# Edge attention over three layers: the end of a layer in smaller sub-blocks, with the clears of the head moved

### Which function is being tuned?

```python
def layer(nf, ef, src, dst, W_ni, W_nj, W_fij, W_node, attn, bias):
    f_out = (nf @ W_ni)[src] + (nf @ W_nj)[dst] + ef @ W_fij + bias
    f_out = leaky_relu(f_out, 0.2).reshape(-1, H, D)
    e = einsum('ehd,hd->eh', f_out, attn)
    a = exp(e - segment_max(e, dst)[dst])
    a = a / segment_sum(a, dst)[dst]
    m = (nf @ W_node).reshape(-1, H, D)[src] * a[:, :, None]
    return segment_sum(m, dst).mean(axis=1), f_out.mean(axis=1)
h = relu(layernorm(x))
for l in range(3): h, ef = layer(h, ef, ...)
return x + h
```

### What was edited?

The last 10 groups are cut into sub-blocks of 2 groups instead of 4 (8, 8, 8, 8 and 6 columns), so a layer has 53 sub-blocks instead of 51. The stage with filling matmuls begins 4 groups earlier (`END` is group 188). From group 194 on PE takes one group through all its steps before the next, with 2 and 4 fillings in between. After the bulk, 4 of the first 8 node gathers stay ahead of the scatter to `fix_tab`, the other 4 come behind it. In the head the clears wait until `nf_tab` is written, and GpSimd may be 20 groups ahead instead of 16. The last store of `ef_new` comes behind the last stores of sums. The diff, cut:

```diff
-LEAD0 = 16
+LEAD0 = 20
+ZEARLY = 4
-KEEP_WARM = 3
+KEEP_WARM = 4
+FILL_TURN = 2
+FILL_EDGES = 4
...
-    NB = -(-T // SB)
+    SUB = ([range(g, g + GB) for g in range(0, NG - 10, GB)]
+           + [range(g, g + 2) for g in range(NG - 10, NG, 2)])
+    NB = len(SUB)
...
-        END = NG - 10
+        END = NG - 14
+        TIGHT = NG - 8
...
-                    if l < L - 1:
-                        store_ef(q0 + NS - 1)
                     for b in range(SUBS * (NS - 1) + 1, NB):
                         store_u(k0 + b)
                     if l < L - 1:
+                        store_ef(q0 + NS - 1)
                         load_ef(q0 + NS)
...
-                    gather_z(0)
+                    gather_z(0, part_cols[0][:ZEARLY])
                     eng.wait_ge(fix_clear, 16 * -(-NCOL * UR // FIXW))
                     eng.wait_ge(j, l * JS + JS)
                     eng.indirect_dma_start(fix_tab[:, :],
...
                                            ).then_inc(u_fixed, 16)
+                    gather_z(0, part_cols[0][ZEARLY:])
                     for a in range(1, NPART):
-                        gather_z(a)
+                        gather_z(a, part_cols[a])
...
                     warm(END, WARM_UP)
-                    for g in range(END, NG - 1):
+                    for g in range(END, TIGHT):
                         turn(g)
                         scores(g - 1)
                         edges(g)
-                        if g < NG - 2:
-                            warm(g + 1, KEEP_WARM)
+                        warm(g + 1, KEEP_WARM)
+                    turn(TIGHT)
+                    scores(TIGHT - 1)
+                    edges(TIGHT)
+                    scores(TIGHT)
+                    for g in range(TIGHT + 1, NG - 2):
+                        turn(g)
+                        warm(g + 1, FILL_TURN)
+                        edges(g)
+                        warm(g + 1, FILL_EDGES)
+                        scores(g)
+                    turn(NG - 2)
+                    warm(NG - 1, FILL_TURN)
+                    edges(NG - 2)
                     turn(NG - 1)
                     edges(NG - 1)
                     scores(NG - 2)
...
                 eng.wait_ge(first_zero, 1)
+                eng.wait_ge(tab_out, 16)
                 for s in range(NS):
                     eng.dma_start(first_blk[:, s * SUP * D:(s * SUP + sup_w(s)) * D],
...
+                    for g in (NG - 6, NG - 4):
+                        k = k + 1
+                        take_xT(g)
+                        weigh(k)
+                        widen(k, 0)
+                        lower(g)
+                        widen(k, 1)
+                        widen(k, 2)
+                        take_scores(g)
+                        take_xT(g + 1)
+                        widen(k, 3)
+                        lower(g + 1)
+                        lay_out(k)
+                        take_scores(g + 1)
...
+                    for b, g in ((NB - 4, NG - 6), (NB - 3, NG - 4)):
+                        soften(b)
+                        product(b)
+                        leaky(g)
+                        add_up(b, 0)
+                        add_up(b, 1)
+                        add_up(b, 2)
+                        add_up(b, 3)
+                        leaky(g + 1)
                     soften(NB - 2)
+                    product(NB - 2)
                     leaky(NG - 2)
-                    product(NB - 2)
                     add_up(NB - 2, 0)
                     leaky(NG - 1)
                     add_up(NB - 2, 1)
+                    soften(NB - 1)
                     add_up(NB - 2, 2)
-                    soften(NB - 1)
                     add_up(NB - 2, 3)
                     product(NB - 1)
```

More of the change, by code:

```diff
@@ L55, in egat_kernel @@
     HALF = [(0, D // 2), (D // 2, C)]
-    assert NQ * NCOL == N and HD == P and FULL < P and E < P * T and NB == NS * SUBS
+    assert NQ * NCOL == N and HD == P and FULL < P and E < P * T
     def sup_w(s):
@@ L61, in sub_w, with sub_at, sub_of, subs_to @@
     def sub_w(b):
-        return min(SB, T - b * SB)
+        return min(SUB[b].stop * GT, T) - sub_at(b)
+    def sub_at(b):
+        return SUB[b].start * GT
+    def sub_of(g):
+        return next(b for b in range(NB) if g in SUB[b])
+    def subs_to(q):
+        l, s = divmod(q, NS)
+        return l * NB + sum(sub_at(b) < (s + 1) * SUP for b in range(NB))
     def grp_w(g):
@@ L72, in scores_to @@
         l, b = divmod(k, NB)
-        return l * NG + min((b + 1) * GB, NG)
+        return l * NG + SUB[b].stop
     nf_tab = nc.dram_tensor("nf_tab", (N, D), F32, kind="Internal").ap()
@@ L274, in egat_kernel @@
         WI = 16 * (5 + H)
-        END = NG - 10
-        assert END % GB == 0 and NG == (NB - 1) * GB + 2
+        END = NG - 14
+        TIGHT = NG - 8
+        assert END % GB == 0 and (NG - 10) % GB == 0 and (NG - 2) * GT < T
         REST_SUPS = -(-REST // SUP)
@@ L349, in store_u @@
                     w = sub_w(b)
-                    eng.dma_start(u_blk[:, b * SB * UR:(b * SB + w) * UR], up[k % 2][:, 0:w * UR]
+                    eng.dma_start(u_blk[:, sub_at(b) * UR:(sub_at(b) + w) * UR], up[k % 2][:, 0:w * UR]
                                   ).then_inc(u_out[k % 2], 16)
@@ L454, in gather_cols @@
                         if c == 0 and q >= RING:
-                            eng.wait_ge(prod_done, (q - RING + 1) * SUBS)
+                            eng.wait_ge(prod_done, subs_to(q - RING))
                         n = l * NG + t // GT
@@ L513, in _, with gather_z @@
                                            ).then_inc(end_in, 16)
-                    def gather_z(a):
-                        for b in part_cols[a]:
+                    def gather_z(a, cols):
+                        for b in cols:
                             eng.indirect_dma_start(z[:, b * UR:(b + 1) * UR], None,
@@ L713, in take_scores @@
                         n = n0 + g
-                        k, i = l * NB + g // GB, g % GB
+                        b = sub_of(g)
+                        k, i = l * NB + b, g - SUB[b].start
                         q, a = l * NS + g // GS, g % GS
@@ L788, in _ @@
                     widen(k, 3)
-                    for g in range(END, NG - 1):
-                        k, i = kl + g // GB, g % GB
+                    for g in range(END, NG - 10):
                         take_xT(g)
                         take_scores(g - 1)
-                        if i == 0:
-                            weigh(k)
+                        if g == END:
+                            weigh(k + 1)
                         lower(g)
[L796 to L804, removed]
+                        if g == END:
+                            widen(k + 1, 0)
+                            widen(k + 1, 1)
+                        elif g == END + 1:
+                            lay_out(k)
+                        elif g == END + 2:
+                            widen(k + 1, 2)
+                            widen(k + 1, 3)
@@ new lines, in _ @@
+                    k = k + 2
+                    take_xT(NG - 10)
+                    take_scores(NG - 11)
+                    lower(NG - 10)
+                    weigh(k)
+                    widen(k, 0)
+                    widen(k, 1)
+                    lay_out(k - 1)
+                    take_xT(NG - 9)
+                    take_scores(NG - 10)
+                    lower(NG - 9)
+                    widen(k, 2)
+                    widen(k, 3)
+                    k = k + 1
+                    take_xT(TIGHT)
@@ new lines, in _ @@
+                    take_scores(TIGHT - 1)
+                    lower(TIGHT)
+                    weigh(k)
+                    widen(k, 0)
+                    widen(k, 1)
+                    lay_out(k - 1)
+                    widen(k, 2)
+                    take_scores(TIGHT)
+                    take_xT(TIGHT + 1)
+                    widen(k, 3)
+                    lower(TIGHT + 1)
+                    lay_out(k)
+                    take_scores(TIGHT + 1)
+                    for g in (NG - 6, NG - 4):
+                        k = k + 1
+                        take_xT(g)
+                        weigh(k)
+                        widen(k, 0)
+                        lower(g)
+                        widen(k, 1)
+                        widen(k, 2)
+                        take_scores(g)
+                        take_xT(g + 1)
+                        widen(k, 3)
+                        lower(g + 1)
+                        lay_out(k)
+                        take_scores(g + 1)
@@ L805, in _ @@
+                    k = k + 1
+                    take_xT(NG - 2)
+                    weigh(k)
+                    widen(k, 0)
+                    lower(NG - 2)
                     take_xT(NG - 1)
                     widen(k, 1)
-                    lay_out(k - 1)
                     lower(NG - 1)
@@ L996, in slice_b @@
```

(52 more changed lines are left out.)

### What did one profiled run look like?

One profiled execution on the slowest core, in us unless ns is written; L12 is line 12 of the kernel. 1 busy time (PEld: TensorE's weight loads), 2 busy tenths in 40 slices (PEclk: granted clock), 3 DMA queues, 4 the chain that ended last, 5 costly groups with the idle time before them and its releaser, 6 DMA issues.

```text
span 3971.4 us, 34593 instructions
## 1 busy us (share of the span) xinstructions
PE 2746.0 (69%) x8951; PEld 1956.7 (49%) x8960; DVE 2177.2 (55%) x5339; ACT 1572.2 (40%) x3374; POOL 2455.2 (62%) x2589
## 2 busy tenths in 40 slices
PE   3277777777778337777777777742777777777774
PEld 1155555555555325555555555531555555555553
DVE  4155556565566416555555556641556555555654
ACT  0144444444445214444444444420434443443443
POOL 5666666666663466666666666546666666666662
PEclk7555555555556555555555555555555555555555
DMA  5123233232322312323223232231222223222212
GB/s 193 43 69 116 80 99 92 82 107 81 108 85 78 104 43 81 104 80 105 88 85 104 83 113 77 83 103 44 63 89 81 88 74 98 73 73 89 81 56 90
DMA packets 131420, 345.96 MB, mean 87 GB/s; under 512 B 48155, under 2 KB 89007, under 8 KB 111651
## 3 DMA queue, kind: packets, MB, share of 16 engines
q1 hardware_dynamic: 45892, 282.18, 19.0%
q0 software_dynamic: 82496, 46.67, 7.4%
q10 hardware_dynamic: 2838, 14.91, 1.0%
HBM read 130.86 MB, written 212.74 MB: 87 GB/s over the span
## 4 chain that ended last, share of the span: by engine, by line
another core or an unknown queue 32%; ACT 18%; PE 17%; DVE 16%; issue 15%; DMA 1%; DVEq 1%; ACTq 0%; SPq 0%
PE f_ps L576 7%; DVE U L1095 6%; PE f_ps L585 5%; ACT wide_ps L744 5%; ACT f_low L709 5%; ACT xT L700 4%; PE xT_ps L566 3%; ACT up L755 3%; DVE U L1080 2%; DVE lr L1029 2%; DVE rows L1018 1%; DVE mx L1047 1%; DMA U<-fix_tab 1%; PE f_ps L595 1%
## 5 line engine op out<-in xcount | busy, mean ns | idle before, releaser
L462 POOL DMA_INDIRECT rows<-nf_tab,src_sb x2418 | 2287.0, 946 | 1259.6 <-issue 667.4
L576 PE MATMUL f_ps<-xT,w_edge 97*128 97x512 f32 x1212 | 1187.5, 1082 | 856.7 <-ACT xT L700 752.8
L585 PEld LDWEIGHTS f_ps<-w_out,lr 128*128 128x128 f32 x4836 | 1131.0, 323 | 647.2 <-issue 430.0
L1029 DVE TENSOR_TENSOR lr<-f_ps,f_low 128x512 f32<-128x512 f32 x606 | 414.0, 683 | 1481.0 <-ACT f_low L709 1173.5
L585 PE MATMUL f_ps<-w_out,lr 128*128 128x36 f32 (+1 forms) x4836 | 1034.9, 367 | 27.4 <-DVE lr L1029 16.6
L1095 DVE TENSOR_TENSOR_SCAN U<-wide_ps,U 128x272 f32<-128x272 f32 (+1 forms) x1224 | 795.8, 713 | 2.3 <-ACT wide_ps L744 1.8
L576 PEld LDWEIGHTS f_ps<-xT,w_edge 97*128 97x128 f32 x1212 | 308.5, 314 | 965.6 <-ACT xT L700 828.4
L566 PE MATMUL xT_ps<-ident,rows 128*97 128x128 f32 x2418 | 677.3, 432 | 151.3 <-remote 86.1
L722 ACT ACTIVATE sc<-f_ps 128x16 f32<-128x16 f32 x606 | 114.4, 189 | 1304.0 <-remote 1154.7
L566 PEld LDWEIGHTS xT_ps<-ident,rows 128*97 128x97 f32 x2418 | 518.0, 278 | 162.6 <-issue 158.2
L700 ACT ACTIVATE xT<-xT_ps 97x512 f32<-97x512 f32 x606 | 362.0, 597 | 297.2 <-PE xT_ps L566 105.7
(11 more groups left out here) (141 smaller groups left out, 707.4 us busy)
## 6 DMA issues: line engine op xcount, KB each, us to landing
u_tab<-up SPq DMA_DIRECT2D x150, 1088.0 KB
rows<-nf_tab,src_sb POOLq DMA_INDIRECT x2418
first_st<-edge_first SPq DMA_DIRECT2D x48, 768.0 KB
ef_tab<-ef_new SPq DMA_DIRECT2D x32, 768.0 KB
ef_st<-ef_tab SPq DMA_DIRECT2D x32, 768.0 KB
edge_first<-first_st ACTq DMA_DIRECT2D x16, 768.0 KB
ef_st<-in_edge_attr_dram SPq DMA_DIRECT2D x16, 672.0 KB
U<-fix_tab SPq DMA_DIRECT2D x3, 1062.5 KB
```

The costliest lines, as they stand in the source:

```text
L462: eng.indirect_dma_start(rows[q % RING][:, c * K:c * K + D], None, nf_tab[:, :], bass.IndirectOffsetOnAxis(ap=src_sb[:, t:t + 1], axis=0)) ...
L576: eng.matmul(f_ps[n % 3][:, 0:grp_w(g) * P], w_edge[l][:, :], xT[y][0:K, 0:grp_w(g) * P], start=True, stop=True).then_inc(f_ready, 1)
L585: mm = eng.matmul(f_ps[n % 3][:, u * m:(u + 1) * m], lr[y][:, u * P:(u + 1) * P], w_out[l][:, 0:m], start=True, stop=True)
L1029: eng.tensor_tensor(lr[y][:, 0:w], f_ps[n % 3][:, 0:w], f_low[y][:, 0:w], ALU.max).then_inc(lr_ready, 1)
```

### How fast was the old version?

| | before |
|---|---|
| time, median of 3 runs | 3972.36 us (3963.59 to 3975.31) |
| profiled execution, its own time | 3973.19 us |
| its span | 3971.4 us |
| PE, PEld busy | 2746.0 us (69%), 1956.7 us (49%) |
| DVE, ACT, POOL busy | 2177.2 us (55%), 1572.2 us (40%), 2455.2 us (62%) |
| DMA moved | 345.96 MB |

### What happened to the run time?

Change in run time: +0.71%.

The changed kernel takes 4002.94 us (median of 10 runs, 3993.6 to 4006.62); the kernel before takes 3974.0 us beside it (median of 10, 3963.59 to 3984.56). The ratio is 1.0071 with a 95% interval of 1.0058 to 1.0085: 28 us slower, where 29 us faster was forecast.

What follows compares the result with a forecast made beforehand. In the bulk no engine is full: PE, ScalarE and VectorE hand groups over at the slow clock. Layer ends about 17 us, scatter 12, head nothing: 29 us off 3972 gives 3943 us, 8 times in 10 between 3922 and 3966.

Steps and rivals of the forecast that it cites:

- Groups one by one: Layer ends from group 194: a group alone takes about 5.0 us, some 0.5 us slower each, giving back 3 us.
- The clock in the same groups: Groups from 194 on: priced with edge matmuls of 1.1 us; a fall back to the slow clock counted only toward slower.
- A shorter end: Layer end, edge matmul of group 200 to last copy of sums: 16.8 us becomes about 12 with smaller sub-blocks.
- The fast stage four groups earlier: Layer ends: starting the filling-matmul stage four groups earlier costs no second warm-up and gives about 4 us a layer.
- The head: Before the first layer: first gather up to 10 us sooner, but held by the counting; nothing was put there.
- The scatter four gathers earlier: Behind each layer's bulk: four gathers fewer ahead give 5 us in the last layer, 3.5 in each other, 12 in all.
- The strongest way to a slower kernel: Clears hold two counting steps 10 us each; five groups a layer lose 2.5 us each; near 3998 us; slower: chance 0.06.

### Why the prediction of 29 us faster was wrong

The parts of the change, each measured against the kernel before, add up to the measured loss of 28 us: GpSimd's lead of 20 groups instead of 16 +13 us, sub-blocks of 2 groups with the last 8 groups taken one by one +18, the fast stage (the one with filling matmuls) four groups earlier +7, the moved clears -3 (within their noise), the moved node gathers -7. Their intervals together leave some 11 us either way, so the match is partly luck. The fourth filling was in none of them, and the later store of `ef_new` only together with the small sub-blocks.

Two causes of about the same size make up most of the loss. One is the order one by one: with the small sub-blocks alone the kernel took 1.0014 of the time before, with the order as well 1.0045, 12 us more (5 to 20). The other is the longer lead, which cost 13 us alone (9 to 17).

- **Groups one by one, forecast to give back 3 us a layer.** This is the step that failed most. The forecast took 5.0 us for a group alone and 4.4 us for a group before, 0.5 us more for each of six. The 5.0 us are right at the full clock: in all three layers groups 199 and 200 follow after 5.1 or 5.2 and 4.8 us. The 4.4 us are a mean over groups 192 to 200, which holds a stretch still under row gathers; the seven steps that the order replaces, 194 to 201, took 4.0 us each before (28.2 us in all, the mean of the layers) and 5.4 after (37.6). The difference is 8 to 10 us a layer, not 3. Some of it belongs to the small sub-blocks: with them in PE's old order the stretch took 31 us.

- **The clock in the same groups, forecast to stay full.** Of the 24 groups from 194 on in three layers, 8 have an edge matmul of 2.05 to 2.07 us (1.2 GHz) instead of 1.12 (2.4 GHz), against 3 in the kernel before, though no row gather runs there any more. The mean granted clock from 194 to 201 is 0.86, 0.86 and 0.73 of full speed in the three layers, before 0.86, 0.86 and 0.81, over longer stretches. In the last layer groups 196 and 197 follow after 6.8 and 7.0 us (edge matmuls of groups 195 and 196):

```profile
3907.28 2.07 PE L592 MATMUL f_ps<-xT,w_edge 97*128 97x512 f32 x2
...
3914.06 2.07 PE L592 MATMUL f_ps<-xT,w_edge 97*128 97x512 f32 x2 [1.29 <-ACT xT L729]
```

With six steps of 5.0 us and the measured last one of 2.3 us the stretch would be 32.3 us, an estimate: 4 of the 9 us lost in a layer are then there at the full clock, and the other 5 lie in the longer steps, up to group 198, where PE ran in part at the slow clock. Whether the clock alone made those long, no run shows. At the full clock a group alone exposes five handovers, from PE to ScalarE, back to PE, to ScalarE, to VectorE and to PE; before, the transposes of one group and their copy ran under the leaky ReLU of the group behind it.

The chain of one group at the full clock, in the changed kernel's last layer (group 199):

```profile
3930.65 0.66 PE L582 MATMUL xT_ps<-ident,rows 128*97 128x128 f32 x4
...
3931.34 0.60 ACT L729 ACTIVATE xT<-xT_ps 97x512 f32<-97x512 f32 x1 [0.27 <-PE xT_ps L582]
...
3931.99 1.12 PE L592 MATMUL f_ps<-xT,w_edge 97*128 97x512 f32 x2 [0.26 <-ACT xT L729]
...
3933.15 0.60 ACT L738 ACTIVATE f_low<-f_ps 128x512 f32<-128x512 f32 x1 [0.88 <-PE f_ps L592]
...
3933.78 0.69 DVE L1103 TENSOR_TENSOR lr<-f_ps,f_low 128x512 f32<-128x512 f32 x1 [0.65 <-ACT f_low L738]
3934.53 0.97 PEld L601 LDWEIGHTS f_ps<-w_out,lr 128*128 128x128 f32 x8 [1.04 <-DVE lr L1103]
...
3935.44 0.66 PE L582 MATMUL xT_ps<-ident,rows 128*97 128x128 f32 x4
```

From the transposes at 3930.65 to those of the next group at 3935.44 it is 4.8 us. Each row from the copy to the weight load waits for the row above it.

- **A shorter end, forecast to win 4.8 us a layer.** Right as a length: from the edge matmul of group 200 to the last copy of sums it went from 16.8 to 11.2 us (forecast 12), and from group 201 to `u_end` 3.7 to 4.2 us are won. It was not free. With small sub-blocks and the later store of `ef_new` alone, 3 us a layer are won there and 3 lost in the groups ahead, and the kernel is 6 us slower.
- **The fast stage four groups earlier, forecast to win 4 us a layer.** Alone it cost 7 us in all. The 4.4 us a group were measured where GpSimd had all but finished: in the kernel before, its last row gather of the last layer starts at 3869.3 us, as group 194 is turned, eight groups before the end. Four groups earlier GpSimd still gathers, and in the changed kernel PE's results there reach ScalarE late and the clock falls back: ScalarE waits until 3876.42 us for rows that PE turned at 3871.57, and the edge matmul of group 190 takes 2.07 us again:

```profile
3871.57 0.60 PE L582 MATMUL xT_ps<-ident,rows 128*97 128x128 f32 x4
...
3876.42 0.60 ACT L729 ACTIVATE xT<-xT_ps 97x512 f32<-97x512 f32 x1 [1.77 <-remote]
...
3877.07 2.07 PE L592 MATMUL f_ps<-xT,w_edge 97*128 97x512 f32 x2 [2.58 <-ACT xT L729]
```

- **The head, forecast at nothing.** Right for the clears (no difference alone: the counting ended no later, though its waits of up to 10 us stayed), wrong as a whole: I read only the counting and did not price the longer lead. Alone it costs 13 us. GpSimd before gathered until 153.2 us and paused until 161.6, just as PE began; with 20 groups of lead it gathers on, and in the changed kernel rows that PE's records have turned by 167.3 us are copied at 194.5, 27 us later. That the gathers cause the delay is inferred, not shown.
- **The scatter four gathers earlier, forecast to win 12 us.** The mechanism held, the size was halved: 7 us alone. In the last layer 4.5 of the forecast 5 us came; between the layers, where I counted 3.5 us twice, the distances move by up to 8 us both ways and no gain can be read.
- **The strongest way to a slower kernel**, clears that hold the counting for 20 us and five groups a layer at the slow clock for 2.5 us each, was half right. The clears cost nothing that shows. The slow clock did come, in 8 groups instead of 15, and goes with at most some 5 us a layer (the estimate above), 16 in all, where 37.5 were named. Its terms add up to 4000.5 us, not to the 3998 that it gave; that this is near the measured 4003 us is luck, since the 13 us of the longer lead are not in it.

### What carries over to other kernels?

A pace is to be read from exactly the groups that a new order replaces, and under the same neighbours: a mean over a stretch that is in part under another engine's gathers gives the wrong price. Passing items one by one costs the handovers for each item, and here more groups met the slow clock as well; the order cost some 7 us a layer in the last groups, beyond the small sub-blocks, and shortened the end by 1 us. Measure a longer lead of one engine by itself before it goes in with other changes: here 4 more groups of lead bought nothing and cost 13 us, and 2 groups fewer changed nothing in the end.

### What did the runs show of the hardware?

While GpSimd issues row gathers back to back (0.95 us each, 1.25 us apart), results of PE often reach ScalarE much later than the end of PE's records: by 9 and 27 us at the changed kernel's start. In the bulk this is regular. In the kernel before, PE's transposes are recorded at 3787.37 and 3791.59 us, and the copy that waits for the first of them starts at 3796.14:

```profile
3787.37 1.15 PE L566 MATMUL xT_ps<-ident,rows 128*97 128x128 f32 x4
...
3791.59 1.15 PE L566 MATMUL xT_ps<-ident,rows 128*97 128x128 f32 x4
...
3792.78 0.95 POOL L462 DMA_INDIRECT rows<-nf_tab,src_sb  x1 [0.30 <-issue]
3793.29 0.18 ACT L722 ACTIVATE sc<-f_ps 128x16 f32<-128x16 f32 x1 [5.87 <-remote]
...
3796.14 0.60 ACT L700 ACTIVATE xT<-xT_ps 97x512 f32<-97x512 f32 x1 [1.49 <-remote]
...
3796.37 0.95 POOL L462 DMA_INDIRECT rows<-nf_tab,src_sb  x1 [2.65 <-remote]
```

The copy starts 2.4 us after the last gather ended. Between 300 and 1200 us ScalarE has 52 waits of more than 3 us (355 us in all), and 51 of them end between two gathers that are over 1 us apart; from 1550 to 2500 and from 2850 to 3800 us, in the bulk of the other two layers, 90 of 111 do. That PE is held by the gathers is an inference from this pattern and from the two leads, not shown: GpSimd's pause ends with the same result of PE that ScalarE waits for, so the two ends would fall together anyway, and no run took the gathers away. The Trainium skill (page "Perfetto Trace Analysis", section "Summary: the profiler window per engine type") says that the end of a TensorE record is an estimate; the trace fits that, since rows recorded as turned by 3788.5 us were copied only at 3796.14 us, and ScalarE stood idle for the last 1.5 us before. Whether the matmul ended late or its signal travelled late, no view here shows.
